# First attention of a one-core perceiver kernel: an early exponential, five idle matmuls, and one semaphore for each half of a key stack

**Profile.** How to read it: one execution, slowest core, us unless ns; L and a number is a source line. 1 busy time by engine, 2 the same in 40 slices (tenths; PEclk the granted TensorE clock), 3 DMA queues, 4 the chain that set the end, 5 groups by cost and what they waited for, 6 DMA issues and landing times.

```text
span 697.6 us, 10987 instructions
## 1 busy us (share of the span) xinstructions
PE 585.2 (84%) x3934; PEld 382.6 (55%) x3934; DVE 480.6 (69%) x944; ACT 382.9 (55%) x668; POOL 205.9 (30%) x204
## 2 busy tenths in 40 slices
PE   7989999988999999998969666649407888889997
PEld 5355445544544556786534222229107567779996
DVE  2328878887887902799745999995797444656775
ACT  2324468767776786445535676664823233556663
POOL 2031260999900000000100005550220010268884
PEclk9999789999999999999979978878857999999999
DMA  8576708657756143904830000000000795000000
GB/s 225 95 111 82 83 16 97 79 66 91 86 64 77 30 123 87 301 8 106 173 118 0 0 1 1 0 0 1 0 0 1 271 427 236 1 1 1 2 1 16
DMA packets 31369, 53.73 MB, mean 77 GB/s; under 512 B 11090, under 2 KB 24378, under 8 KB 29122
## 3 DMA queue, kind: packets, MB, share of 16 engines
q1 hardware_dynamic: 31316, 53.04, 35.6%
HBM read 37.02 MB, written 1.10 MB: 55 GB/s over the span
## 4 chain that ended last, share of the span: by engine, by line
PE 45%; DVE 28%; SPq 9%; DMA 8%; issue 5%; ACT 4%; DVEq 1%; POOL 1%; ACTq 0%; POOLq 0%
PE PS L1132 7%; SPq L396 6%; DMA kst<-k_lo 6%; DVE y L1870 5%; PE PS L734 5%; DVE EB L1912 5%; PE PS L704 4%; PE PS L682 4%; PE PS L1146 3%; PE PS L1002 3%; PE PS L1013 3%; PE PS L650 2%; DVE prod L1760 2%; PE PS L610 2%; DVE mxp L1651 2%
## 5 line engine op out<-in xcount | busy, mean ns | idle before, releaser
L1651 DVE TENSOR_REDUCE mxp<-PS 128x1 f32<-128x1024 f32 x128 | 154.1, 1222 | 35.5 <-PE PS L682 33.8
L1226 ACT ACTIVATE prob<-PS 128x512 f32<-128x512 f32 x256 | 141.5, 599 | 51.8 <-PE PS L704 49.8
L704 PE MATMUL PS<-qst,kst 51*128 51x256 f32 x512 | 111.4, 327 | 2.7 <-ACT prob L1226 1.6
L704 PEld LDWEIGHTS PS<-qst,kst 51*128 51x128 f32 x512 | 75.8, 194 | 67.5 <-ACT prob L1226 56.0
L682 PE MATMUL PS<-kst,qst 49*128 49x512 f32 x256 | 104.2, 485 | 8.3 <-DMA kst<-k_lo 5.6
L734 PE MATMUL PS<-prob,vst 128*17 128x256 f32 x1024 | 87.6, 402 | 0.2 <-ACT prob L1226 0.2
L1594 POOL TENSOR_TENSOR AM<-AM,EB 128x4096 f32<-128x4096 f32 x4 | 35.4, 8855 | 127.9 <-ACT EB L1362 127.9
L1132 PE MATMUL PS<-z_part,gu_part 128*128 128x256 f32 x432 | 61.4, 295 | 0.9 <-POOL gu_part L1604 0.6
L1132 PEld LDWEIGHTS PS<-z_part,gu_part 128*128 128x128 f32 x432 | 56.8, 200 | 1.6 <-issue 0.7
L1870 DVE MAX8 y<-Asc 128x8 f32<-128x128 f32 x256 | 50.9, 281 | 6.0 <-ACT Asc L1337 6.0
L682 PEld LDWEIGHTS PS<-kst,qst 49*128 49x128 f32 x256 | 44.8, 193 | 15.6 <-DMA kst<-k_lo 6.7
(11 more groups left out here) (382 smaller groups left out, 1046.2 us busy)
## 6 DMA issues: line engine op xcount, KB each, us to landing
kst<-k_hi SPq DMA_DIRECT2D x32, 256.0 KB, 8.3
gup<-in_gupT_dram SPq DMA_DIRECT2D x4, 2048.0 KB, 24.1
kst<-k_lo SPq DMA_DIRECT2D x16, 256.0 KB, 8.7
down<-in_downT_dram SPq DMA_DIRECT2D x4, 1024.0 KB, 26.0
ctxT<-in_ctxT_dram SPq DMA_DIRECT2D x6, 512.0 KB, 6.8
ctxn<-in_ctx_dram SPq DMA_DIRECT2D x1, 3072.0 KB, 18.4
ctxT<-in_ctxT_dram SPq DMA_DIRECT2D x1, 2048.0 KB, 9.7
w<-in_L_xattn_W_dram SPq DMA_DIRECT2D x2, 1024.0 KB, 6.2
```

The costliest lines, as they stand in the source:

```text
L704: last = nc.tensor.matmul(bank(4 + i % 2)[:, u * T:(u + 1) * T], kst[b:b + 51, p % STACKS, (2 * j + u) * P:(2 * j + u + 1) * P], qst[b:b + ...
L1226: nc.scalar.activation(prob[:, i % BUFS, :], bank(4 + i % 2), ACT.Exp, scale=HD ** -0.5)\
L1651: nc.vector.reduce_max(mxp[:, par, s:s + 1], PS[:, 2 * par:2 * par + 2, :].rearrange("p a b -> p (a b)"), AX).then_inc(S("s_free"), 1)
```

**Starting point.**

| quantity | value |
| --- | --- |
| time, median of 3 runs | 694.86 us (692.23 to 695.24) |
| the profiled execution | 699.68 us, of which the span shows 697.6 us |
| TensorE (PE) busy | 585.2 us, 84% of the span |
| VectorE (DVE) busy | 480.6 us, 69% |
| ScalarE (ACT) busy | 382.9 us, 55% |
| mean granted TensorE clock | 0.917 of full speed |

**Reference program.**

```python
def _L0_xattn_ref(x, context, context_mask, Wq, Wk, Wv, Wo):
    HEADS = 16
    B, N, _ = x.shape
    M = context.shape[1]
    hd = DIM // HEADS
    scale = hd ** (-0.5)
    q = (x @ Wq).reshape(B, N, HEADS, hd).transpose(0, 2, 1, 3)
    k = (context @ Wk).reshape(B, M, HEADS, hd).transpose(0, 2, 1, 3)
    v = (context @ Wv).reshape(B, M, HEADS, hd).transpose(0, 2, 1, 3)
    scores = jnp.einsum('bhid,bhjd->bhij', q, k) * scale
    scores = jnp.where(context_mask[:, None, None, :], scores, max_neg)
    attn = jax.nn.softmax(scores, axis=-1)
    out = jnp.einsum('bhij,bhjd->bhid', attn, v)
    return out.transpose(0, 2, 1, 3).reshape(B, N, DIM) @ Wo
...
x = x + _L0_xattn_ref(_layernorm(x, axis=-1), ctx_768, mask_BxS2_bf1, ...)
x = x + _L0_attn_ref(...)   # then _L0_ffn_ref, _L1_xattn_ref, _L1_attn_ref, _L1_ffn_ref
```

**Change tried.** ScalarE gets a one-column exponential ahead of the last two value copies. TensorE gets five 128x128 matmuls, whose result nobody reads, behind the last score tiles before it waits for the last value copies. The six DMAs of a key stack, which all counted on one semaphore, count on one for each head, and the scores of a head wait for its own three DMAs alone; SyncE and GpSimd, which need whole stacks, wait for both.

```diff
--- before.py
+++ after.py
@@ -351,7 +351,7 @@
                 return divmod(i, SLOTS)
             return i % 4 // 2, 2 * (i // 4) + i % 2
 
-        WARM_START, WARM_GATHER = 36, 16
+        WARM_START, WARM_FIRST, WARM_GATHER = 36, 5, 16
         WEIGHT_BANK = (3, 6, 7)
         AHEAD = 2
         V_GROUP = [(4, 6), (4, 6), (4, 6), (4,), (4,)]
@@ -438,7 +438,7 @@
                 load_masks(s)
             def load_stack(p, par):
                 for to, frm in stack_rows(p, par):
-                    move(to, frm, f"kst_in{p % STACKS}")
+                    move(to, frm, f"kst_in{p % STACKS}_{par}")
 
             def load_queries(p):
 
@@ -543,7 +543,8 @@
                     gather(p - 1, slice(0, 2), "o_in0")
                 if p == PAIRS - 2:
                     for n in range(STACKS):
-                        sp.wait_ge(S(f"kst_in{n}"), 96 * ((PAIRS - 1 - n) // STACKS + 1))
+                        for par in range(2):
+                            sp.wait_ge(S(f"kst_in{n}_{par}"), 48 * ((PAIRS - 1 - n) // STACKS + 1))
                     load_weights(0)
                 if p + 1 < PAIRS:
                     send_max(p + 1)
@@ -674,8 +675,9 @@
                 t, c = divmod(s, 4)
                 b = 64 * par
                 cs = slice(c * 1024 + u * 512, c * 1024 + (u + 1) * 512)
+                if s == 0 and u == 0:
+                    pe.wait_ge(S(f"kst_in{p % STACKS}_{par}"), 48 * (p // STACKS + 1))
                 if s == 0 and u == 0 and par == 0:
-                    pe.wait_ge(S(f"kst_in{p % STACKS}"), 96 * (p // STACKS + 1))
                     pe.wait_ge(S(f"q_in{p % QB}"), 128 + 96 * (p // QB))
                 if u == 0:
                     pe.wait_ge(S("s_free"), 2 * n + par + 1)
@@ -786,6 +788,8 @@
                 scores_chunk(c)
             fill_v(4, iter((2 * GS, "row", 2 * GS + 1, 2 * GS + 2)))
             scores_chunk(2 * GS + 3)
+            for _ in range(WARM_FIRST):
+                nc.tensor.matmul(bank(7)[:, 0:P], ident[:, :], ident[:, :], start=True, stop=True)
             pe.wait_ge(S("kv_high"), 2 * CH + 16)
             for n in range(AHEAD):
                 slot_t(n)
@@ -1216,6 +1220,7 @@
                 nc.scalar.copy(ostage[0:O_ROWS, par, :], sums_of(p, par)[0:O_ROWS])\
                     .then_inc(S("o_staged"), 1)
 
+            nc.scalar.activation(prob[:, 0, 0:1], eps[:, 0:1], ACT.Exp)
             for n in range(14, 16):
                 keep_v(n)
             for p in range(PAIRS):
@@ -1551,8 +1556,9 @@
                 link(nc.gpsimd.tensor_tensor(new[:, 1], new[:, 1], part[:, 0], ALU.add))
 
             pool.wait_ge(S("fill"), 2 * CH + 16)
-            for n, loaded in enumerate((192, 96, 96)):
-                pool.wait_ge(S(f"kst_in{n}"), loaded)
+            for n, loaded in enumerate((96, 48, 48)):
+                for par in range(2):
+                    pool.wait_ge(S(f"kst_in{n}_{par}"), loaded)
             link(nc.gpsimd.memset(power_v[:, 0, 0, :], 1.0))
             link(nc.gpsimd.memset(power_v[:, 1, 0, :], 0.0))
             link(nc.gpsimd.tensor_copy(power_v[:, :, 1, :], pw[:, 0:2, :]))
@@ -1571,7 +1577,8 @@
             nc.gpsimd.memset(wraw[64:P, :, 5, :], 1.0).then_inc(S("wraw_set"), 1)
             pool.wait_ge(S("wraw_set"), 1)
             for n in range(STACKS):
-                pool.wait_ge(S(f"kst_in{n}"), 96 * ((PAIRS - 1 - n) // STACKS + 1))
+                for par in range(2):
+                    pool.wait_ge(S(f"kst_in{n}_{par}"), 48 * ((PAIRS - 1 - n) // STACKS + 1))
             link(nc.gpsimd.memset(wv1[C1:P, 1, :], 0.0))
             link(nc.gpsimd.memset(zc[C1:P, 1, :], 0.0))
 
```

**Effect.** The kernel now needs 1.0% less time.

With the change the kernel takes 689.51 us (681.54 to 696.28, median of 12 runs) against 693.97 us (689.11 to 700.7, 12 runs) before: a ratio of 0.990 with a 95% interval of 0.9864 to 0.9936, so 4.4 to 9.4 us less; the two medians are 4.5 us apart. Executions of one kernel lie about 2% apart here, and a ratio compares only those within 1.5% of their kernel's fastest, so it can differ from the ratio of the medians (0.9936 here). The profiled execution took 688.67 us, with a span of 686.9 us and a mean granted clock of 0.925.

What follows compares the result with a forecast made beforehand. It took TensorE at a granted clock of 0.53 to bound the first slots and the key stack's DMAs the later pairs; 694.9 - 5.5 - 4.5 = 684.9 us, predicted as 685, between 680 and 690.5.

Steps and rivals of the forecast that it cites:

- The wait for the key stack: Later pairs: split semaphores let slots 20 and 21 run before the last DMA lands; five stacks at 1.23 us, counted 5.5 us.
- The low clock at the start of the pair loop: First slots of the pair loop: filling TensorE's gap may keep the clock up; 6 us, counted 4.5 us with the table.
- The early table load: Start of the exponentials: the table load of 1.28 us leaves the path, counted within the 4.5 us.
- The prediction's doubt about that gap: TensorE's 1.14 us gap alone may not lower the clock: a later pair's 1.88 us gap was followed by no slow steps.
- its time without the clock's gain: Whole kernel if the clock's gain fails to come: about 688.5 us.

**Why the time came out in the range, and which step failed.**

The main cause of the gain is the split of the semaphores. With that part alone the kernel took 690.53 us beside 697.58, a ratio of 0.9887 (0.9805 to 0.9968), and in a second set of runs 691.46 beside 696.78; the whole change gave 0.990 on one chip and 0.9878 on another. Below, the first pair is the time from VectorE's cast of the first maximum's row, just ahead of the loop over pairs of heads, to the second such cast, and the five pairs are the time from there to the seventh; their key stacks are loaded inside the loop.

*The wait for the key stack.* The prediction said that TensorE stood idle until the last of six DMAs had landed, though the first three, all that the next two slots (a pair has 32) read, were there earlier; five pairs would save 1.23 us each, counted as 5.5 us. The mechanism was right. The waits of TensorE's score matmuls for the stack, 5.6 us before, are gone from the trace, and the five pairs took 114.8 instead of 122.8 us with the whole change and 116.4 with the semaphores alone: 6.4 to 8.0 us, more than the 5.5. The transfers of the first half landed 4.5 to 5.7 us ahead of their use, as the prediction wanted. Its count was off in two ways. Only four of the five stacks made TensorE wait before, 1.88, 2.01, 0.66 and 1.02 us; of these 5.6 us the semaphores alone left 1.5, which fits 1.23 us as the most that a wait can lose; the whole change left none in one trace and 0.3 in another, which is better than that, and no run shows why. And the term left out the clock. Twice in the trace of the kernel before, at 172.6 and 220.4 us, the granted clock fell to half for 3.4 us, 1.4 and 0.6 us behind the end of such a wait (in the 6 us ahead of the first fall TensorE was busy for 3.99); in none of the six traces of kernels with split semaphores is there a fall near these times, and with the shared semaphore and the other two pieces one of the two is. 3.4 us at half clock do the work of 1.7 us, so at most 2 x 1.7 = 3.4 us lie there, an estimate; what the waits leave unexplained is 8.0 - 5.6 = 2.4 us with the whole change and 6.4 - (5.6 - 1.5) = 2.3 with the semaphores alone. That 5.5 came so near is in part luck: one stack too many in the count, and the clock left out.

*The low clock at the start of the pair loop.* The prediction said that loading the exponentials' table early and filling a 1.14-us gap of TensorE with idle matmuls might hold the clock, and counted 4.5 us for it. This is the step that failed: in place of 4.5 us won, the first pair was 3.9 us longer in one execution and 0.3 us shorter in another. The gap was filled and the table load left the path, but the clock fell all the same, some 5 us later (81.7 instead of 77.0), behind a wait of TensorE for VectorE's maxima, and it lasted 24 us instead of 17 in the profiled execution: the first pair took 33.3 instead of 29.4 us. Why the low clock lasted so long stays open. A second execution of the same kernel had it from 86.0 to 96.3 us, and a first pair of 29.1 us. The size of the term was sound: with the two reciprocals of VectorE moved behind the first pair's maxima, the clock held through that pair, which took 24.5 us, 4.9 less than before. But the moved work made TensorE wait 1.41 us at its end, the clock fell there, and the second pair took 30.6 us, so the kernel, at 689.37 us beside 697.58 (ratio 0.9877), was no faster than the change. The early table load brought about half of its 1.28 us: the first exponential starts 0.70 instead of 1.32 us behind the value copies. What fails is the thought that one gap sets the clock: without the idle matmuls the clock outlived the same 1.14 us and fell 1.0 us behind the next wait, 0.86 us long.

The prediction's doubt about that gap was well founded, and its time without the clock's gain, about 688.5 us, is the nearest to the 689.51 us that was measured. The range of 680 to 690.5 us held because it had room for that case, and by 1 us only.

*The early exponential and the idle matmuls by themselves.* With them alone and the shared semaphore the kernel took 695.02 us beside 697.58, ratio 0.9947 (0.9908 to 0.9987). The trace of that kernel has a first pair of 30.7 us, longer than before, so nothing in it shows that this comes from where they act; beside the semaphores they added nothing that is clear of the noise: on one chip the whole change took 688.56 us and the semaphores alone 691.46, and the ratios, 0.9878 and 0.9839, order the two the other way. That is not settled to better than about 3 us.

*The rest of the kernel.* In the two profiled executions 7.6 us of the difference lie behind the seventh cast, in stages that are the same in both kernels (473.8 and 466.2 us). They can't be put down to the change: a second execution of the same changed kernel took 472.3 us there, and a kernel with only the exponential and the idle matmuls 466.6. They go with the clock: in the eight traces it was low for 80 us of this stretch where that took 466.2 and 466.6 us, for 86 where it took 470.1, and for 92 to 99 where it took 472.3 to 474.4. Two traces of the changed kernel differ there by 6.1 us, nearly as much as the change is worth.

*The clock as a page has it.* The Trainium skill, "TensorE: Matmul & The Clock Gate" (Part 1: The HAM clock gate), says that the throttled state is the default and that activity releases it. The falls in the first pairs fit that, since in each of the eight traces the clock falls 0.6 to 2.4 us behind a wait of TensorE; the way back fits less well, since with the change TensorE was busy for every us from 88 to 104 and the clock stayed at 0.50.

**What to carry to other kernels.**

Where a consumer waits on one semaphore for transfers that it reads in parts, count each part on its own, and price it by the work that can run before the last part lands, here two slots, together 1.23 us, for each wait that the trace shows, four in five pairs. Then look how far ahead of its use the last part arrives: here it lands just as it is read, so this split has nothing more to give. Before gaps of TensorE are filled to keep its clock, look for the next engine that it will wait for a few us further on: here the fall of the clock came later, behind a wait for VectorE, and the low clock was not removed. Judge such a change by the stretch that it touches and by many runs, since the stages behind it differed by 6 us between two executions of one kernel.

**What was not expected of the hardware.**

The low clock of the first pairs has no fixed length: in eight traces it lasted from 10 us (77.8 to 88.0) to 24 us (81.7 to 105.5), and in the same kernel 10 us in one execution and 20 us in another, with TensorE busy nearly all of it. Its start doesn't follow from the length of one wait either: behind waits of 0.84, 0.86 and 1.14 us it fell in some executions and stayed up in others; behind those of 1.41 and 1.54 us it fell within 1.2 us, but in the kernel before a wait of 1.88 us in the third pair passed without a fall. What decides it stays open. The time of a run goes with it: of twelve runs of the changed kernel the fastest, 681.54 us, had a mean granted clock of 0.939 and the slowest, 696.28 us, one of 0.912.
